# Stores dealt in turn to two DMA queues, and x loaded by GpSimd, in a pairwise bilinear kernel

### What does this kernel compute?

```python
NUM_FIELDS, EMBED = 32, 64
PAIRS = list(combinations(range(NUM_FIELDS), 2))       # 496 pairs
# feature_emb: (4096, 32, 64) f32, W: (496, 64, 64) f32
v_i = feature_emb[:, idx_i, :]
v_j = feature_emb[:, idx_j, :]
proj = jnp.einsum('bpe,pfe->bpf', v_i, W)
return proj * v_j                                      # (4096, 496, 64) f32
```

### What does the change do?

SP keeps stores 0, 2, 4 and 6 of each tile (3776, 1216, 2240 and 896 KB). ScalarE issues stores 1, 3 and 5 (3264, 2752 and 1728 KB) on its own queue: the first two behind its copy of the second half of x turned, the last behind its copy of the next tile's first half. The loads of x (1024 KB each) move from ScalarE to GpSimd, with the same wait for the last unit of the tile before. The waits of VectorE and TensorE, the places and all arithmetic stay.

```diff
         @block.sync
         def _(sp):
             def tile(t, buffer, first, last):
-                for k in range(STORES):
+                for k in range(0, STORES, 2):
                     sp.wait_ge(unit_done, t * UNITS + LAST_UNIT_OF_STORE[k] + 1)
                     a, n = STORE_START[k], STORE_COLS[k]
                     sp.dma_start(out[bass.ds(t * P, P), a:a + n], stage_of(k)).then_inc(stored[STORE_PLACE[k]], 16)
...
         @block.gpsimd
         def _(pool):
+            def load_x(t, buffer):
+                pool.dma_start(x_rows[:, buffer, :], x[bass.ds(t * P, P), :]).then_inc(x_landed[buffer], 16)
+
+            def tile(t, buffer, first, last):
+                if not last:
+                    if not first:
+                        pool.wait_ge(unit_done, t * UNITS)
+                    load_x(t + 1, 1 - buffer)
+
+            load_x(0, 0)
             nc.gpsimd.memset(identity[:, :], 0.0).then_inc(identity_zeroed, 1)
...
+            over_tiles(tile)
 
         @block.scalar
         def _(act):
-            def load_x(t, buffer):
-                act.dma_start(x_rows[:, buffer, :], x[bass.ds(t * P, P), :]).then_inc(x_landed[buffer], 16)
+            def store(t, k):
+                act.wait_ge(unit_done, t * UNITS + LAST_UNIT_OF_STORE[k] + 1)
+                a, n = STORE_START[k], STORE_COLS[k]
+                act.dma_start(out[bass.ds(t * P, P), a:a + n], stage_of(k)).then_inc(stored[STORE_PLACE[k]], 16)
...
             def tile(t, buffer, first, last):
-                if not last:
-                    if not first:
-                        act.wait_ge(unit_done, t * UNITS)
-                    load_x(t + 1, 1 - buffer)
                 evacuate_turned(2 * t + 2, 1, slot_at(SECOND_PLACE))
+                store(t, 1)
+                store(t, 3)
                 if not last:
                     evacuate_turned(2 * t + 3, 0, slot_at(NEXT_PLACE))
-
-            load_x(0, 0)
+                store(t, 5)
+
             evacuate_turned(1, 0, FIRST_TURN_SLOT)
             over_tiles(tile)
```

### Where does the old version spend its time?

The page is one execution under the profiler, slowest core; times in us unless marked ns, Lnnn a source line. Parts: engine busy times, 40 slices in busy tenths (PEclk is TensorE's granted clock), DMA queues, the critical chain, the costliest instruction groups (busy, mean ns, idle before and its releaser), DMA issues.

```text
span 1339.4 us, 13212 instructions
## 1 busy us (share of the span) xinstructions
PE 1271.5 (95%) x5504; PEld 655.8 (49%) x5504; DVE 1177.3 (88%) x1504; ACT 66.8 (5%) x65; POOL 0.7 (0%) x6
## 2 busy tenths in 40 slices
PE   7999999999999999999999999999999999999994
PEld 3555444545545544545554454545445444454552
DVE  5999888988988989899898998989988988998994
ACT  0000000000000000000000000000000000000000
POOL 0000000000000000000000000000000000000000
PEclk9999999999999999999999999999999999999997
DMA  9999999999999999999999999999999999999997
GB/s 393 423 431 432 425 431 427 421 433 426 421 429 425 419 429 425 424 424 410 432 423 419 426 421 424 425 419 423 419 419 433 425 425 426 398 428 420 417 408 337
DMA packets 39227, 562.89 MB, mean 420 GB/s; under 512 B 4480, under 2 KB 4864, under 8 KB 10496
## 3 DMA queue, kind: packets, MB, share of 16 engines
q1 hardware_dynamic: 34560, 528.50, 93.6%
q10 hardware_dynamic: 4608, 33.56, 6.0%
HBM read 41.94 MB, written 520.09 MB: 420 GB/s over the span
## 4 chain that ended last, share of the span: by engine, by line
PE 52%; DMA 40%; DVE 6%; issue 0%; ACT 0%; DVEq 0%
DMA out<-stage 40%; PE slot L249 29%; PE slot L257 21%; DVE stage L295 6%; PE slot L214 3%; DMA x_rows<-x 1%; ACT x_turned L192 0%; DVEq L293 0%; DVEq L107 0%
## 5 line engine op out<-in xcount | busy, mean ns | idle before, releaser
L295 DVE TENSOR_TENSOR stage<-slot,x_rows 128x512 f32<-128x512 f32 (+15 forms) x1504 | 1177.3, 853 | 145.9 <-PE slot L249 95.3
L249 PE MATMUL slot<-w,x_turned 64*128 64x512 f32 (+5 forms) x2624 | 1077.2, 538 | 39.8 <-DVE stage L295 38.2
L257 PE MATMUL slot<-w,x_turned 64*128 64x512 f32 (+3 forms) x2368 | 971.8, 540 | 0.6
L257 PEld LDWEIGHTS slot<-w,x_turned 64*128 64x128 f32 x2368 | 396.9, 189 | 415.4 <-DVE stage L295 260.6
L249 PEld LDWEIGHTS slot<-w,x_turned 64*128 64x128 f32 x2624 | 416.6, 188 | 217.1 <-DVE stage L295 165.1
L192 ACT ACTIVATE x_turned<-slot 128x1024 f32<-128x1024 f32 x64 | 65.5, 1023 | 1228.7 <-PE slot L214 1228.7
L214 PE MATMUL slot<-identity,x_rows 128*128 128x128 f32 x512 | 70.8, 282 | 8.7 <-DMA x_rows<-x 8.7
L214 PEld LDWEIGHTS slot<-identity,x_rows 128*128 128x128 f32 x512 | 55.5, 142 | 32.0 <-issue 28.2
L192 ACT ACT_TABLE_LOAD x1 | 1.3, 1283 | 1.2 <-PEq L316 1.2
L181 POOL TENSOR_SCALAR_AFFINE_SELECT identity<-identity 128x128 f32<-128x128 f32 x1 | 0.3, 292 | 0.2 <-POOL identity L179 0.2
L179 POOL MEMSET identity<- 128x128 f32 x1 | 0.2, 204 | 0.3 <-POOLq L316 0.3
## 6 DMA issues: line engine op xcount, KB each, us to landing
out<-stage SPq DMA_DIRECT2D x32, 3776.0 KB, 18.9
out<-stage SPq DMA_DIRECT2D x32, 3264.0 KB, 18.9
out<-stage SPq DMA_DIRECT2D x32, 2752.0 KB, 17.1
out<-stage SPq DMA_DIRECT2D x32, 2240.0 KB, 19.5
out<-stage SPq DMA_DIRECT2D x32, 1728.0 KB, 18.4
out<-stage SPq DMA_DIRECT2D x32, 1216.0 KB, 17.0
x_rows<-x ACTq DMA_DIRECT2D x32, 1024.0 KB, 12.0
out<-stage SPq DMA_DIRECT2D x32, 896.0 KB, 18.2
```

The source lines that it names most:

```text
L249: done = nc.tensor.matmul(even_slot[:, col:col + cols], x_turned[0:EMBED, i // 2, :], w[0:EMBED, wcol:wcol + cols], start=True, stop=True)
L257: done = nc.tensor.matmul(odd_slot[:, col:col + cols], x_turned[EMBED:P, i // 2, :], w[EMBED:P, wcol:wcol + cols], start=True, stop=True)
L295: done = nc.vector.tensor_tensor(stage_of(k)[:, a:a + n], slot[:, col:col + n], x_rows[:, buffer, j * EMBED:j * EMBED + n], MULT)
```

### What were the times without the change?

| what | value |
|---|---|
| time, median of 3 runs | 1341.54 us |
| time of the profiled execution | 1341.27 us |
| span of the profiled execution | 1339.4 us |
| TensorE matmul busy (PE) | 1271.5 us, 95% |
| VectorE busy (DVE) | 1177.3 us, 88% |
| ScalarE busy (ACT) | 66.8 us, 5% |
| GpSimd busy (POOL) | 0.7 us |
| mean granted clock of TensorE, share of full speed | 0.981 |
| share of 16 DMA engines taken by SP's queue (q1) | 93.6% |
| share of 16 DMA engines taken by ScalarE's queue (q10) | 6.0% |

### What was predicted before the run?

The prediction took the DMA engines to bound the kernel: VectorE's 1.5 us a tile might vanish, but waiting moves elsewhere, so 562.89 MB at an unchanged 420 GB/s again gives 1340 us, with a range of 1325 to 1356.

### Faster or slower?

The kernel now needs 0.6% more time.

The changed kernel takes 1349.36 us, the median of six runs (1346.62 to 1351.77), against 1341.43 us before (1341.24 to 1341.65): a ratio of 1.006, 95% interval 1.0048 to 1.0072. That is 7.9 us. The time has also become less steady, 5.2 us from the fastest run to the slowest where it was 0.4 us. The profiled execution took 1350.36 us.

What follows compares the result with a forecast made beforehand.

Steps and rivals of the forecast that it cites:

- The bound: Whole kernel: DMA engines nine tenths busy or more in every slice but the last, 562.89 MB at a mean of 420 GB/s.
- the likeliest case, no change: Whole kernel: same bytes at the same rate, 1340 us; within 0.2% had a chance of 0.38.
- the wait: VectorE, once a tile, for store 6 issued just before the tile starts: its 1.5 us should shrink or vanish.
- The step that failed: VectorE's wait: compute runs ahead until another place fills, the waiting moves there, and the sum is again 1340 us.
- half the rate: Stores 4 and 6: each queue moves 3.2 MB at about 210 GB/s, some 15 us or less against 16.84 to 18.26.
- The rival: DMA engines: alternating two stores and a GpSimd load costs about 1%, 416 GB/s, about 1355 us; slower by over 0.2%: 0.28.
- GpSimd's part: First load of x: GpSimd may start it a microsecond later, of which a busy DMA hides most.

### Why was the prediction wrong?

- **The bound was named rightly.** The prediction said that the DMA engines bound the kernel, full in every slice. Before the change they had 1336.6 us of packets in a span of 1339.4 us, and afterwards 1338.2 us in 1348.4 us. It forecast 1340 us with 1325 to 1356 us as its range, and gave a loss of over 0.2% a chance of 0.28. The measured 1349.36 us lies inside the range, but the likeliest case, no change, was not what came: the kernel is 0.6% slower (ratio 1.0048 to 1.0072).
- **Store 6 did land sooner, but the wait did not shrink.** It was expected in some 15 us or less and took 15.7 us instead of 18.2. VectorE's waits for stores were to shrink or vanish; they grew from 45.0 to 59.2 us. The prediction looked only at one of the two waits on the place that stores 2 and 6 share, and it was right that this one, for store 6, was the one that counted before (44.8 of the 45.0 us). The other is at the end of the tile, where the fields of store 6 may be written only when store 2 has landed. Store 2 went from 17.0 to 19.2 us, in the slowest tile to 22.2 us, and 52.6 of the 59.2 us are now waits for it.
- **The step that failed is that compute would run ahead until another place fills, with the same bytes at an unchanged rate, 1340 us.** It took for granted that a wait of VectorE leaves the DMA engines full. With one queue it nearly does: when the store that VectorE waits for lands, a median of 9.6 us of issued work is still to be started. With the stores in two queues a later store is worked off beside the earlier one, so that less is left when the earlier one lands, 7.1 us in the median and 3.8 us at the least. After VectorE's wait that ended at 551.5 us the engines fell to a share of 0.31 from 560 to 562 us, until the next big store was issued at 562.7 us. Such holes, moments in the middle of the run with at most 12 packets in flight, add up to 11.9 us of all sixteen engines instead of 2.4 us. The idle time of the engines rose from 2.7 to 10.2 us, and this is the main cause of the 7.9 us.
- **Sharing was reckoned in bytes, and it goes by rows.** The prediction gave each queue half the rate. On the engine that comes last, rows of store 2 (0.37 us) and of store 3 (0.82 us) take turns in the slowest tile, so that six of the seven steps between its rows of store 2 are 1.18 us. Over all tiles the rows of store 2 start within a median of 13.0 us instead of 9.9 us. By these steps a store with short rows loses most beside one with long rows.
- **The rival had about the size, and another mechanism.** It was that alternating costs the engines 1% of their rate, for 1355 us. The mean did fall from 420 to 417 GB/s, but a row of 30208 bytes takes a median of 1119 ns in both traces and one of 9728 bytes 366 ns: the engines are hardly slower (1.6 us of packet time), they stand still more often.
- **GpSimd's part was judged rightly.** The first x lands 2 us later (TensorE waits 10.7 us for it instead of 8.7), and a busy DMA hides it: with x loaded by GpSimd and all stores left in one queue the kernel took 1341.76 us, as before. With the stores dealt and x left on ScalarE's queue it took 1374.85 us. So it is the dealing that costs, and the move of x to GpSimd takes some 25 us of that cost back, which nothing in the prediction foresaw.
- **What shows the path.** With stores 2 and 6 in places of their own, and the W of fields 22 to 30 left out to make room, the stores dealt over two queues took 1340.23 us and in one queue 1341.18 us. With the shared place kept and store 2 alone put on GpSimd's queue, where it landed in 18.4 us, the kernel took 1344.01 us. As long as the place is shared, loss and holes go together: no loss and 2.4 us of holes before, none and 1.7 us with only x moved, 2.4 and 5.1 us with store 2 on GpSimd's queue, 7.9 and 11.9 us with the change, 33 and 28.0 us with x on ScalarE's queue. In the last one the rows of store 6 also took longer, 11 us per engine in total, which is not explained. With places of their own the dealt stores still had 5.2 us of holes and no loss; there a few late engines set the end in either kernel, and that this is why is argued from the last windows and was not tried.

### What carries over to other kernels?

When the DMA engines are the bound, a second queue adds no rate; the Trainium skill, "DMA: Bandwidth & Descriptors", section "Rules for kernel authors", says so of spreading over the issuing engines, and the trace agrees: it was 420 GB/s before and 417 after. What it does change is the order in which transfers end, so look for the buffer with the least time between its store and its next use, on both sides if two stores share it, and ask what is still in the queues when its wait ends. A wait for a store costs nothing as long as that backlog lasts until the next big store is issued: with a median of 9.6 us of issued work left, 45.0 us of such waits were nearly free before the change, and with 7.1 us left 59.2 us were not after it.

### What did the runs show of the hardware that was not expected?

- The rows of one store can end far apart. Of a store 2 of the kernel before, landed at 501.09 us, the first 120 rows had started by 494.61 us and the last eight started from 497.61 us on, one after the other, as on one late engine. A gap of over 1 us ahead of the last eight rows stands in 23 of the 32 stores 2 of that kernel, in 9 with only x moved to GpSimd's queue, and in 4 with the change. With store 6 in a place of its own and one queue, the share of the DMA engines was 0.19 from 1330 to 1335 us, that of three engines, when the others had ended. Which engines they are, and why they are late, was not seen.
- Two queues can alternate on an engine row by row, though the rows differ in length: steps of 1.18 us for a row of 9728 and one of 22016 bytes.
- Stores of 64 rows on two queues moved 316 GB/s where stores of 128 rows moved 420, with the same bytes: 1789.5 us.
